# A query projection split in thirds and an output tile moved behind the scores

### What is the reference?

```python
# x: 4 x 512 x 512 float32; 32 query heads, 8 key/value heads of 64; SW = 128
proj = x @ W_qkv
q, k, v = jnp.split(proj, (NQ * HD, (NQ + NKV) * HD), axis=-1)
q = _apply_rope(q.reshape(B, L, NKV, QM, HD), cos, sin)
k = _apply_rope(k.reshape(B, L, NKV, HD), cos, sin)
attn = jnp.einsum('bqhmd,bkhd->bhmqk', q, k) * sm_scale
attn = jnp.where((q_pos >= k_pos) & (q_pos < k_pos + SW), -jnp.inf, attn)
w = jax.nn.softmax(jnp.concatenate([attn, sink], axis=-1), axis=-1)[..., :-1]
out = jnp.einsum('bhmqk,bkhd->bqhmd', w, v).reshape(B, L, NQ * HD)
attn_out = out @ W_out
```

### What was edited?

The 12 products of "q0" for the next unit were issued as 6 early and 6 late in step 4. Now 4 are early in step 4, 4 late in step 4, and 4 early in step 5. Output tile 0 moves from the early to the late turn of step 5, and VectorE's addition of it moves behind the maximum. ScalarE copies the projection out of M in step 5, ahead of the exponentials, and no longer at the end of step 4; VectorE's half swap of the projection (`rope_swap`) moves from step 4 to step 5, and GpSimd's rotation moves behind the candidate and the spread of step 5.

```diff
--- before.py
+++ after.py
@@ -373,17 +373,13 @@
                         pe.wait_ge(o_norm, 2 * u)
                     else:
                         pe.wait_ge(v_done, u + 2)
-                    project("q0", b + 1, 0, 6)
-                if st in (5, 6, 7) and before:
-                    if st == 5:
-                        if this:
-                            pe.wait_ge(rope_in, NBLOCK * u + 5)
-                        if b == 1:
-                            pe.wait_ge(raw_lo, 3 * g + 2)
-                        pe.wait_ge(o_lo, 2 * u)
-                    elif this:
+                    project("q0", b + 1, 0, 4)
+                if st == 5 and this:
+                    project("q0", b + 1, 8, 12)
+                if st in (6, 7) and before:
+                    if this:
                         pe.wait_ge(x_added, QT * (u - 1) + (1 if st == 6 else 3))
-                    t = {5: 0, 6: 1, 7: 3}[st]
+                    t = {6: 1, 7: 3}[st]
                     project_out(t, s.M[:] if this else s.S[:, t, :])
 
             def late_turn(g, b, st, before, this):
@@ -400,7 +396,14 @@
                     pe.wait_ge(spread_done, 2 * u)
                     transpose_spread()
                 if st == 4 and this:
-                    project("q0", b + 1, 6, 12)
+                    project("q0", b + 1, 4, 8)
+                if st == 5 and before:
+                    if this:
+                        pe.wait_ge(rope_in, NBLOCK * u + 5)
+                    if b == 1:
+                        pe.wait_ge(raw_lo, 3 * g + 2)
+                    pe.wait_ge(o_lo, 2 * u)
+                    project_out(0, s.M[:] if this else s.S[:, 0, :])
                 if st == 6 and before:
                     if this:
                         pe.wait_ge(x_added, QT * (u - 1) + 2)
@@ -587,10 +590,10 @@
                             put_candidate(b, 4)
                     if st == 5 and this:
                         denominators(2 * u, 0)
-                        rotate(NBLOCK * u + 4, full)
                         candidate(u, 5)
                         put_candidate(b, 5)
                         spread_out(2 * u)
+                        rotate(NBLOCK * u + 4, full)
                     if st == 6 and this:
                         rope_rest(NBLOCK * u + 4, full)
                         candidate(u, 6)
@@ -708,14 +711,14 @@
                         rope_evacuate(NBLOCK * u + 3, None)
                     if st == 4 and before:
                         o_split(2 * u - 1, 1)
+                    if st == 5 and this:
+                        rope_evacuate(NBLOCK * u + 4, u + 2)
                     if this if st >= 1 else before:
                         exponentials(g, b, st, before)
                     if not this:
                         continue
                     if st == 0:
                         rope_evacuate(NBLOCK * u + 2, None)
-                    if st == 4:
-                        rope_evacuate(NBLOCK * u + 4, u + 2)
                     if st == 1:
                         rope_split(NBLOCK * u + 2, full)
                     if st == 3:
@@ -845,6 +848,8 @@
                         reciprocals(2 * u)
                     if st == 3 and before:
                         normalise(2 * u - 1)
+                    if st == 5 and before:
+                        add_output(u - 1, b - 1, 0, s.M[:] if this else s.S[:, 0, :])
                     if st == 6 and before:
                         add_output(u - 1, b - 1, 2, s.M[:] if this else s.S[:, 2, :])
                     if st == 7 and this:
@@ -865,10 +870,10 @@
                     if st == 3:
                         take_bit(2)
                     if st == 4:
-                        rope_swap(NBLOCK * u + 4, full)
                         select(u, 2)
                         take_bit(3)
                     if st == 5:
+                        rope_swap(NBLOCK * u + 4, full)
                         select(u, 3)
                     if st == 6:
                         select(u, 4)
```

### Where does the old version spend its time?

The page is one execution under the profiler, slowest core; times in us unless marked ns, Lnnn a source line. Parts: engine busy times, 40 slices in busy tenths (PEclk is TensorE's granted clock), DMA queues, the critical chain, the costliest instruction groups (busy, mean ns, idle before and its releaser), DMA issues. The chain is left out here.

```text
span 2876.5 us, 42520 instructions
## 1 busy us (share of the span) xinstructions
PE 2546.5 (89%) x12460; PEld 1950.6 (68%) x12460; DVE 2002.8 (70%) x3277; ACT 1559.4 (54%) x3725; POOL 1238.6 (43%) x1100
## 2 busy tenths in 40 slices
PE   4899998999989998999986899995799999799997
PEld 3677666766667666666664676774577777588886
DVE  2788878888788888887884767766476666344543
ACT  2676766767667676676763332322466655342331
POOL 2665766657566565665652300000111111244443
PEclk9999999999999999999997999998799999899999
DMA  3212212122121221212212211113111111110000
GB/s 105 59 49 56 63 49 60 49 56 62 50 60 49 57 60 46 66 49 57 60 45 96 84 42 45 48 44 131 45 38 44 45 37 30 46 43 15 15 0 30
DMA packets 101802, 149.87 MB, mean 52 GB/s; under 512 B 13760, under 2 KB 51136, under 8 KB 100672
## 3 DMA queue, kind: packets, MB, share of 16 engines
q1 hardware_dynamic: 101568, 147.08, 18.6%
HBM read 59.86 MB, written 19.01 MB: 27 GB/s over the span
## 5 line engine op out<-in xcount | busy, mean ns | idle before, releaser
L827 DVE TENSOR_TENSOR b_pT_lo<-T,b_pT_hi 128x512 fp32r<-128x512 f32 x512 | 329.5, 683 | 114.5 <-ACT b_pT_hi L704 112.5
L780 DVE TENSOR_REDUCE b_mx<-S 128x2 f32<-128x1024 f32 x256 | 311.7, 1218 | 89.1 <-PE S L436 89.1
L673 ACT ACTIVATE b_probs<-S,b_nm 128x512 f32<-128x512 f32 x512 | 350.6, 699 | 0.0
L450 PE MATMUL T<-ident,b_probs 128*128 128x128 f32 x2048 | 274.5, 278 | 34.1 <-ACT b_probs L673 18.4
L450 PEld LDWEIGHTS T<-ident,b_probs 128*128 128x128 f32 x2048 | 242.6, 143 | 81.5 <-issue 45.2
L704 ACT CAST b_pT_hi<-T 128x512 fp32r<-128x512 f32 x512 | 274.7, 587 | 39.7 <-PE T L450 33.7
L467 PE MATMUL O<-b_pT_hi,b_v 128*128 128x512 f32 x512 | 224.6, 439 | 27.5 <-DVE b_pT_lo L827 27.3
L502 POOL TENSOR_TENSOR b_rope_x<-b_rope_x,b_cos 128x512 f32<-128x512 f32 (+1 forms) x98 | 161.5, 1648 | 180.3 <-DVE b_rope_s L808 180.1
L467 PE MATMUL O<-b_pT_lo,b_v 128*128 128x512 f32 x512 | 205.5, 401 | 0.0
L436 PE MATMUL S<-b_kl,b_qs 128*128 128x512 f32 x512 | 182.0, 436 | 0.0
L328 PE MATMUL M<-xT_hi,b_wq_hi 128*128 128x512 f32 x392 | 167.7, 428 | 15.0 <-POOL b_wq_lo L553 11.7
(11 more groups left out here) (251 smaller groups left out, 7262.7 us busy)
## 6 DMA issues: line engine op xcount, KB each, us to landing
b_qs<-b_rope_h SPq DMA_DIRECT2D x130, 128.0 KB, 2.3
b_qs<-b_rope_l SPq DMA_DIRECT2D x130, 128.0 KB, 2.3
d_q_raw<-in_w_ternary SPq DMA_DIRECT2D x96, 128.0 KB, 2.0
b_idx<-in_idx SPq DMA_DIRECT2D x33, 260.0 KB, 2.6
b_kh<-b_rope_h SPq DMA_DIRECT2D x66, 128.0 KB, 2.3
b_kl<-b_rope_l SPq DMA_DIRECT2D x66, 128.0 KB, 2.3
w<-b_wsel SPq DMA_DIRECT2D x32, 260.0 KB, 2.1
e_kh<-e_hi SPq DMA_DIRECT2D x64, 128.0 KB, 2.4
```

The lines of the kernel that those rows point to most:

```text
L450: last = nc.tensor.transpose(s.T[:, i, P * t:P * (t + 1)], probs[:, head % 2, t, P * kt:P * (kt + 1)], s.ident[:])
L673: last = nc.scalar.activation(probs[:, h % 2, t, :], s.S[:, 2 * ((st - 1) % 2) + i, :], ACT.Exp, bias=nm[:, h % 2, t:t + 1], scale=SCALE, ...
L780: nc.vector.reduce_max(mx[:, st % 2, :], s.S[:, 2 * (st % 2):2 * (st % 2) + 2, :], AX.X).then_inc(mx_done, 1)
L827: nc.vector.tensor_tensor(pT[1][:, i, :], s.T[:, i, :], pT[0][:, i, :].bitcast(F32), ALU.subtract).then_inc(t_lo, 1)
```

### What were the times without the change?

| what | before |
|---|---|
| median of 3 runs (lowest to highest) | 2871.51 us (2869.87 to 2880.82) |
| profiled execution, its span | 2878.68 us, 2876.5 us |
| PE busy | 2546.5 us (89%) |
| DVE busy | 2002.8 us (70%) |
| ACT busy | 1559.4 us (54%) |
| POOL busy | 1238.6 us (43%) |
| mean granted TensorE clock | 0.963 of full speed |

### What did the forecast say?

TensorE was taken to bound the first attention; 1.25 us of stops and about 0.3 us of slower products, less the late rotation's delays, gave 1.1 to 1.2 us in 31 units, about 36 us: 2835 us, between 2812 and 2862 us.

### Faster or slower?

Run time went down by 1.6%.

| | before | after |
|---|---|---|
| median of 4 runs (lowest to highest) | 2872.60 us (2869.87 to 2880.82) | 2828.41 us (2826.60 to 2830.44) |
| profiled execution, its span | 2878.68 us, 2876.5 us | 2829.94 us, 2827.7 us |
| mean granted TensorE clock | 0.963 | 0.961 |

The ratio is 0.9842, with a 95% interval from 0.9823 to 0.9861: the kernel is 1.6% faster, 44.2 us. The mean granted clock agrees within 0.002, and the number of instructions (42520) is the same.

The account below looks back on a forecast made before the run.

Parts of the forecast that it names:

- both stops: TensorE's stops of 0.57 us in step 5 and 0.68 us in step 6 of one unit, both predicted to go.
- one source: ScalarE waits 1.34 us for the query projection's last product; VectorE shuffles behind that copy and is late up to step 6.
- stop rows: TensorE's idle time in steps 5 and 6, counted as gone: 1.25 us a unit.
- slower products: Products around the stops in steps 5 and 6, 0.51 and 0.50 us against 0.40: about 0.3 us a unit gained.
- the late rotation holds ScalarE's split: As step 7 begins, ScalarE waits for GpSimd's rotation: copies some 0.6 us later, transposes perhaps 0.4 us later.
- the next unit's scores come long after the rotated queries: At the next unit's scores: the rotated queries, though later, were claimed to be ready long before; no size given.
- The copy behind the scores: In step 5, ScalarE's projection copy of 0.59 us hides behind the scores, so the first output tile should hardly wait.
- The way to 2890 us: Late rotation holds ScalarE through step 7, later work slips 2 us or more a unit; slower by over 0.5%: chance 0.07.

### Why was the prediction right, and where a step of it was wrong?

**The outcome.** Each of the 32 units of the first attention has eight steps, 0 to 7, and a step is timed on TensorE from its first transpose to that of the next. The forecast was 2835 us, between 2812 and 2862 us, and faster; the kernel took 2828.4 us against 2872.6 us. The main cause of the 44 us is that TensorE no longer stands for VectorE in steps 5 and 6 of the first attention. In the medians over the units these two stops cost 1.93 us in each of 31 units (0.98 us in steps 4 and 5 together, 0.95 us in step 6), and a new one in step 7 takes 0.47 us back. Two edits make most of it. With GpSimd's rotation alone moved behind the spread of step 5, the kernel took 2854.7 us, and step 5 fell from 5.30 to 4.34 us. With VectorE's shuffle moved too it took 2851.0 us. With rotation, shuffle and output tile 0 in their new places, but all products of the projection still in step 4, it took 2848.8 us; the change adds to this the projection in three groups of four products (4, 4 and, in step 5, 4), with ScalarE's copy of it in step 5, and took 2828.4 us. From trace to trace, the first attention took 1428.2, 1409.5, 1408.2, 1399.5 and 1383.8 us: before, with these three partial changes in turn, and after.

**Why step 5 stopped: the step that was wrong.** The prediction said that both stops have one source, ScalarE's wait for the last product and VectorE's shuffle queued behind the copy. That alone makes no stop in step 5; another thing had to come on top. VectorE's bit extraction behind the shuffle took 1.52 us beside GpSimd's rotation, and 0.42 us when the rotation came later. The run with the rotation alone late shows it: the shuffle kept its place and its wait (0.97 us, 0.98 us before), and the stop of step 5 was gone. In the trace of the kernel before, the 32 extractions that had no instruction of GpSimd beside them took 0.41 to 0.43 us, and 33 of those that had one took 1.50 to 1.54 us. The shuffle moved as well gave 2851.0 us, no difference that can be measured from 2854.7 us. In the kernel before, the wait for the copy was thus slack, as long as nothing collided behind it. A late shuffle with the rotation where it stood can't be had, since the rotation reads what the shuffle writes. So the stop went as forecast, but by luck: the prediction moved the rotation only because the shuffle moved, and counted its move as a cost alone. The Trainium skill, in "Advanced Engine Details and Errata", section "Mode Summary", says that the second SBUF port of VectorE is shared with GpSimd, and that VectorE's two-port instructions and GpSimd's block each other; the trace agrees, with 1.52 us against 0.42 us for one 128x520 uint16 instruction, though no run shows which ports this instruction uses. It began 0.45 us after the rotation's first multiplication (715.43 against 714.98) and ended just after it (716.95 against 716.66).

**Why step 6 stopped.** Its stop has that source only in part: from 6.61 us step 6 came down to 6.49 us with the rotation alone late, to 6.24 us with the shuffle late too, to 5.99 us with output tile 0 behind the scores of step 5, and to 5.66 us only with four products moved from step 4 to step 5. A longer step 5 gives VectorE 0.93 us more (5.25 against 4.32 us) for the same work before step 6 needs its additions: the addition that output tile 2 waits for ended 3.16 us after the start of step 6, and 3.52 us after it with all products in step 4. The shorter step 4 loses nothing, since nothing stopped there. ScalarE's copy moved in the same edit, but ScalarE took the high parts of step 6 0.64 us after its start in both kernels, so the copy is not what made the difference. The prediction gave this no part of the gain beyond the copy's place.

**The sum.** The prediction took 1.25 us of stop rows and 0.3 us for slower products, 1.55 us a unit; it was 1.93 us in the medians. This term was mis-sized. Of step 5's 0.98 us the stop row showed 0.57 us. Two things are missing in it. The products start 0.23 us apart and are recorded as 0.40 us long, so the first 0.17 us of a stop lie under the record of the last product; and behind the stop the first product and the third stood 0.35 and 0.34 us ahead of the next one and not 0.23 us, some 0.2 us more. The Trainium skill, in "Perfetto Trace Analysis", section "Tensor Engine Instruction (MATMUL, LD_WEIGHTS)", calls the end of a matmul there estimated from its size; the 0.40 us records at 0.23 us spacing agree.

**The price.** The step that the late rotation holds ScalarE's split, which delays step 7's copies by some 0.6 us and stops the transposes of the spread denominators by perhaps 0.4 us, was right: the split waited 2.02 us, the copies came 0.49 us later in their step, the stop was 0.46 us, 31 times in all, and step 7 grew from 4.97 to 5.44 us. With the split moved behind step 7's copies in three units of four, the stop went in those, and the time rose to 2836.3 us, since the scores of the next unit then waited 17 times for the transfer of the rotated queries (13.9 us). So "the next unit's scores come long after the rotated queries" held for the change, but with less than 2.3 us to spare: that run took the split 2.3 us later.

**The copy behind the scores.** The prediction let ScalarE's copy of the projection, now taken in step 5, hide behind the scores. It ended at 694.42 us and output tile 0, which needs the same bank, started at 694.70 us with no stop, as predicted.

**The other side.** The way to 2890 us, with all of step 7 slipping by 2 us, did not come. The change is fragile in another place: with the shuffle alone at its old place, the kernel took 2917.6 us, and with shuffle and rotation there 2930.5 us. VectorE then stands 3.2 us for a copy that is now taken a step later. Some 18 us of the latter time, an estimate from the lengths of its steps, are TensorE's clock, granted at 0.50 behind stops of up to 2.4 us. The three groups of four pay only together with the late shuffle.

**What stays open.** For the rotation alone the step medians add up to 0.42 us a unit, 13 us, while the first attention was 18.7 us shorter. The rest stands in single long steps: summed over all units, step 0 gave 4.8 us and steps 3 and 4 together 2.5 us. Those of step 0 are the clock. In four units of the kernel before, step 0 took 7.3 us and not 5.7 us, with the granted clock at 0.50 (1.2 GHz) in its first part, behind a stop of TensorE of 2.4 to 2.9 us at the end of step 7. The first rows behind this stop in one of the four, where the granted clock was 0.50 from 417 to 419 us (timeline of TensorE):

```profile
415.60 1.59 PE L450 MATMUL T<-ident,b_probs 128*128 128x128 f32 x8 [2.48 <-issue]
416.85 0.78 PE L328 MATMUL M<-xT_hi,b_wq_hi 128*128 128x512 f32 x1
417.42 0.63 PE L328 MATMUL M<-xT_lo,b_wq_hi 128*128 128x512 f32 x1
417.85 0.63 PE L328 MATMUL M<-xT_hi,b_wq_lo 128*128 128x512 f32 x1
```

With the rotation alone late one such unit was left, and with rotation and shuffle late there were again four, so this part of the gain does not go with the rotation's place. In another unit of the kernel before the stop was 2.79 us long and the clock stayed at 1.00 behind it; what decides between the two was not found.

### What carries over to other kernels?

Before an idle row is put down to a wait, compare the durations of the late engine's own instructions with the same instructions elsewhere in the trace: one that takes 1.5 us here and 0.4 us there may be held by a neighbour, and here moving the neighbour was enough for one of the two stops. When an operation that others wait for is taken a step later, its reader on the next engine must be moved behind the work that others wait for, or the step can cost more than was to be won: 2828.4 us with the shuffle moved, 2917.6 us without. Where TensorE is the limit, count a stop by the distance between starts, from step to step; the idle rows here showed 0.57 us of 0.98 us and 0.68 us of 0.95 us. Beside the medians look at the sum over all units, which holds the long steps that a median leaves out.

### What did the runs show of the hardware?

One VectorE instruction (bit extraction, 128x520 uint16) took 0.42 us by itself and 1.49 to 1.52 us while GpSimd multiplied 128x512 float32 tiles in SBUF. An extraction that had begun 0.09 us before an instruction of GpSimd still took 0.42 us (619.59 and 619.68 us in the kernel before). The extractions on this line, three a unit, took 98.3 us in all before and 64.7 us after the change, from these groups by line of the kernel before, then after (busy us, mean ns):

```profile
L761 DVE TENSOR_SCALAR b_bit<-b_idx 128x520 uint16<-128x520 uint16 x96 | 98.3, 1024 | 0.0
```

```profile
L764 DVE TENSOR_SCALAR b_bit<-b_idx 128x520 uint16<-128x520 uint16 x96 | 64.7, 674 | 0.0
```

VectorE's subtractions of the low parts, which read one operand from PSUM, kept their mean (685 ns after, 683 ns before): two of them took 1.27 us beside the rotation (717.47 us in the kernel before) and 1.29 us with GpSimd idle (693.27 us in the changed one). A TensorE stop of about 0.2 us left no idle row at all: with rotation, shuffle and output tile 0 late, tile 2 started 0.21 us later in its step than in the changed kernel, and its row shows no stop. Behind stops of 2.3 to 2.9 us TensorE's granted clock fell from 1.00 to 0.50 in some units and stayed at 1.00 in others; at 0.50 the products started 0.42 to 0.43 us apart against 0.23 us.
